# Transposes on two row halves, chunks normalised two ahead, head results and store parts in smaller pieces

## The diff under test

In L1's attention each transpose of 128 x 128 becomes two of 64 queries, one on each half of the rows, each half with a PSUM bank of its own, and TensorE waits for both banks to be empty before a tile. Chunk c + 2 instead of c + 1 is normalised ahead of chunk c's values and splits, in both QKV stages, and in L1's MLP after the fifth rounding; the first two chunks' statistics and norms alternate. L2's QKV stage splits Q and K before it adds the bias to the values, and stores each part once it is made. In L2's heads stage six of the eight memsets of K's rows of ones move from VectorE to GpSimd. The two loads of head results in L3's heads stage become eight, one for each head.

```diff
--- before.py
+++ after.py
@@ -811,15 +811,15 @@
 
     def dve_start(self, dve):
 
-        self.dve_stats(dve, 0)
-        self.dve_stats(dve, 1)
-        self.dve_norm(dve, 0)
+        for c in range(2):
+            self.dve_stats(dve, c)
+            self.dve_norm(dve, c)
 
     def dve_next(self, dve, c):
-        if c + 1 < NC:
-            self.dve_norm(dve, c + 1)
         if c + 2 < NC:
-            self.dve_stats(dve, c + 2)
+            self.dve_norm(dve, c + 2)
+        if c + 3 < NC:
+            self.dve_stats(dve, c + 3)
 
     def act_start(self, act):
         self.act_root(act, 0)
@@ -933,6 +933,7 @@
         @block.vector
         def _(dve):
             nt.dve_start(dve)
+            nt.dve_stats(dve, 2)
             dve.wait_ge(loaded, 96)
 
             def values(c):
@@ -990,7 +991,8 @@
 
         def place(part, t, half):
 
-            return pT[part][:, t // TC % 2, half * TC:(half + 1) * TC, (t % TC) * P:(t % TC + 1) * P]
+            at = (t % TC) * P + half * P // 2
+            return pT[part][:, t // TC % 2, :, at:at + P // 2]
 
         @block.sync
         def _(sp):
@@ -1009,14 +1011,16 @@
 
             def turn(t):
                 pe.wait_ge(exps, t + 1)
-                for half in range(2):
-                    if use[0] >= 2:
-                        pe.wait_ge(emptied, use[0] - 1)
-                    for i in range(TC):
-                        mm = pe.transpose(ring[use[0] % 2][:, i * P:(i + 1) * P],
-                                          prob[:, t % 2, (half * TC + i) * P:(half * TC + i + 1) * P], ident[:, :])
-                    mm.then_inc(filled, 1)
-                    use[0] += 1
+                if use[0] >= 2:
+                    pe.wait_ge(emptied, use[0])
+                for kk in range(TB):
+                    for half in range(2):
+                        r = slice(half * P // 2, (half + 1) * P // 2)
+                        mm = pe.transpose(ring[half][:, kk * P // 2:(kk + 1) * P // 2],
+                                          prob[r, t % 2, kk * P:(kk + 1) * P], ident[r, r])
+                        if kk == TB - 1:
+                            mm.then_inc(filled, 1)
+                use[0] += 2
 
             def mix(gr):
                 b = gr * TC // TB
@@ -1069,7 +1073,7 @@
             def empty(t):
                 for half in range(2):
                     dve.wait_ge(his, 2 * t + half + 1)
-                    dve.tensor_tensor(place(1, t, half), ring[use[0] % 2][:, :].rearrange("p (k q) -> p k q", k=TC),
+                    dve.tensor_tensor(place(1, t, half), ring[half][:, :].rearrange("p (k q) -> p k q", k=TB),
                                       place(0, t, half).bitcast(F32), ALU.subtract).then_inc(emptied, 1)
                     use[0] += 1
 
@@ -1106,7 +1110,7 @@
                     act.wait_ge(filled, use + 1)
                     if t % TC == 0 and half == 0 and t >= 2 * TC:
                         act.wait_ge(outs, (t // TC - 1) * KF)
-                    act.activation(place(0, t, half), ring[use % 2][:, :].rearrange("p (k q) -> p k q", k=TC),
+                    act.activation(place(0, t, half), ring[half][:, :].rearrange("p (k q) -> p k q", k=TB),
                                    ACT.Copy).then_inc(his, 1)
 
             for t in range(T + 1):
@@ -1186,8 +1190,11 @@
                     act.wait_ge(wloaded[q // 4], 16)
                     act.activation(hi, src, ACT.Copy).then_inc(whs, 1)
 
-            nt.act_start(act)
-            high(range(4))
+            nt.act_root(act, 0)
+            high(range(2))
+            nt.act_root(act, 1)
+            nt.act_scale(act, 0)
+            high(range(2, 4))
             for c in range(2, NC):
                 nt.act_root(act, c)
             high(range(4, 8))
@@ -1268,8 +1275,6 @@
             for c in range(2, NC):
                 nt.dve_stats(dve, c)
             for c in range(NC):
-                if c + 1 < NC:
-                    nt.dve_norm(dve, c + 1)
                 for j in range(F):
                     n = c * F + j
                     dve.wait_ge(upc, n + 1)
@@ -1278,6 +1283,8 @@
                     dve.tensor_copy(yp[0][:, c % 2, j, :], y[:, n % 4, :]).then_inc(yhs, 1)
                     if j == 2 and c + 1 < NC:
                         split(c + 1)
+                    if j == 4 and c + 2 < NC:
+                        nt.dve_norm(dve, c + 2)
                 if c >= 1:
                     residual(c - 1)
             residual(NC - 1)
@@ -1347,11 +1354,11 @@
                 store(n - 2)
             if n + 1 < self.N:
                 load_v(n + 1)
-            if n == self.PREFETCH:
-                for u in range(2):
-                    sp.wait_ge(self.stored[u], 16 * H)
-                for c in range(NC // B):
-                    self.side.sp_load(sp, c)
+            if 0 <= n - self.PREFETCH < NC // B * self.side.LOADS:
+                if n == self.PREFETCH:
+                    for u in range(2):
+                        sp.wait_ge(self.stored[u], 16 * H)
+                self.side.sp_load(sp, *divmod(n - self.PREFETCH, self.side.LOADS))
         for u in range(2):
             sp.wait_ge(self.stored[u], 16 * self.N)
 
@@ -1486,9 +1493,9 @@
         self.ob = s.ps("out")
         self.loaded = [s.sem(f"loaded{i}") for i in range(self.SLOTS)]
         self.stored = [s.sem(f"stored{i}") for i in range(2)]
-        (self.ones, self.constants, self.staged, self.rowsums, self.maxes, self.high, self.split, self.turned, self.shifted,
+        (self.ones, self.more_ones, self.constants, self.staged, self.rowsums, self.maxes, self.high, self.split, self.turned, self.shifted,
          self.scores, self.exps, self.mixed, self.ocopied) = (s.sem(n) for n in (
-             "k_ones", "v_constants", "v_staged", "row_scores", "maxima", "maxima_hi", "maxima_lo", "maxima_turned",
+             "k_ones", "k_more_ones", "v_constants", "v_staged", "row_scores", "maxima", "maxima_hi", "maxima_lo", "maxima_turned",
              "shift_in_stack", "scores", "exps", "mixed", "out_copied"))
         self.q, self.k = parts
 
@@ -1510,8 +1517,10 @@
         def load(m):
             u = m % self.SLOTS
             self.need(sp, self.scores, 4 * TB * (m - self.SLOTS + 1))
-            if m < self.SLOTS:
-                sp.wait_ge(self.ones, 2 * (m + 1))
+            if m == 0:
+                sp.wait_ge(self.ones, 2)
+            elif m < self.SLOTS:
+                sp.wait_ge(self.more_ones, 2 * m)
             for h in range(2):
                 n, r = 2 * m + h, 64 * h
                 sp.dma_start(self.Q[r:r + 2 * hd, u, :].bitcast(F32),
@@ -1616,9 +1625,8 @@
                         mix(mine, kk, phase)
 
     def dve_program(self, dve):
-        for u in range(self.SLOTS):
-            for h in range(2):
-                dve.memset(self.K[64 * h + 32:64 * h + 64, u, :].bitcast(F32), 1.0).then_inc(self.ones, 1)
+        for h in range(2):
+            dve.memset(self.K[64 * h + 32:64 * h + 64, 0, :].bitcast(F32), 1.0).then_inc(self.ones, 1)
         for m in self.TURNS:
             for k in range(TB):
                 mr, tr = self.ahead(m, k)
@@ -1664,6 +1672,10 @@
                                        ACT.Exp).then_inc(self.exps, 1)
 
     def pool_program(self, pool):
+        for u in range(1, self.SLOTS):
+            for h in range(2):
+                pool.memset(self.K[64 * h + 32:64 * h + 64, u, :].bitcast(F32), 1.0).then_inc(self.more_ones, 1)
+                pool.wait_ge(self.more_ones, 2 * (u - 1) + h + 1)
         for u in range(self.SLOTS):
             pool.memset(self.vs[:, u, :, :, :], 1.0 / self.vscale).then_inc(self.constants, 1)
         for m in range(self.N):
@@ -1698,11 +1710,10 @@
         def _(sp):
             for c in range(NC):
                 b, at = c * C // S, c * C % S
-                sp.wait_ge(his, (c + 1) * 4)
-                sp.wait_ge(los, (c + 1) * 4)
                 for n in range(4):
                     qk, m = divmod(n, KF)
-                    for part, src in enumerate((hi, lo)):
+                    for part, (src, made) in enumerate(((hi, his), (lo, los))):
+                        sp.wait_ge(made, c * 4 + n + 1)
                         h0 = b * H + m * (P // HD)
                         sp.dma_start(g["q2k2"][qk][h0:h0 + P // HD, part, :, at:at + C],
                                      src[:, c % 2, n, :].bitcast(F32)).then_inc(stored, 16)
@@ -1755,15 +1766,11 @@
         @block.vector
         def _(dve):
             nt.dve_start(dve)
+            nt.dve_stats(dve, 2)
             bv = br[:, 2:3 * D:3].rearrange("p (h d) -> p h d", h=H)
 
             def split(c):
                 b = c * C // S
-                for t in range(TC):
-                    dve.wait_ge(vs, c * 2 + t // 2 + 1)
-                    dve.tensor_tensor(V[:, b * H:(b + 1) * H, (c * TC + t) % TB, :],
-                                      bank[6 + t // 2][:, (t % 2) * D:(t % 2 + 1) * D].rearrange("p (h d) -> p h d", h=H),
```

(22 more changed lines are left out.)

## The program it belongs to

```python
# L1 (FiLM conditioned block, one head of width 256)
h = film(rmsnorm(x, norm1_w), cond, film1_w, film1_b)
Q, K, V = h @ q_w + q_b, h @ k_w + k_b, h @ v_w + v_b
attn = softmax(einsum('bnd,bmd->bnm', Q, K) * 256 ** -0.5)
x = x + (einsum('bnm,bmd->bnd', attn, V) @ proj_w + proj_b)
h = film(rmsnorm(x, norm2_w), cond, film2_w, film2_b)
x = x + gelu(h @ mlp_w1 + mlp_b1) @ mlp_w2 + mlp_b2      # width 1024 inside
# L2: conditioned layer norm, QKV for 16 heads of width 16, softmax attention, projection
# L3: layer norm, QKV for 16 heads of width 64 with a layer norm on q and k, softmax attention,
#     projection Wout, then a layer of 8 experts that each choose 256 tokens
```

## Baseline

| | before |
|---|---|
| median of 3 runs | 2238.98 us (2234.78 to 2239.5) |
| profiled execution's own time | 2234.31 us |
| its span | 2232.6 us |
| TensorE (PE) busy | 1870.3 us, 84% |
| VectorE (DVE) busy | 1482.7 us, 66% |
| ScalarE (ACT) busy | 1194.3 us, 53% |
| GpSimd (POOL) busy | 799.6 us, 36% |
| mean granted TensorE clock | 0.903 |

### Profiler output for the unedited kernel

How to read it: one execution, slowest core, us unless ns; L and a number is a source line. 1 busy time by engine, 2 the same in 40 slices (tenths; PEclk the granted TensorE clock), 3 DMA queues, 4 the chain that set the end, 5 groups by cost and what they waited for, 6 DMA issues and landing times. The chain is left out here.

```text
span 2232.6 us, 37253 instructions
## 1 busy us (share of the span) xinstructions
PE 1870.3 (84%) x14290; PEld 1191.7 (53%) x14290; DVE 1482.7 (66%) x2524; ACT 1194.3 (53%) x2050; POOL 799.6 (36%) x726
## 2 busy tenths in 40 slices
PE   6887589779657999998389949999999899994686
PEld 4665367568423333333267735555555455573586
DVE  5554444363338989992668848777777677746695
ACT  2332233232211868887166737777777677732563
POOL 3454340074003030000425534554444344404376
PEclk7999799989875989999689969999999999996798
DMA  5000100100133322110237874444445644325452
GB/s 140 1 1 0 43 8 1 41 1 1 38 113 85 91 43 51 42 32 22 70 104 250 255 211 104 108 106 107 107 107 114 165 108 108 86 86 151 133 145 45
DMA packets 195793, 191.14 MB, mean 86 GB/s; under 512 B 63968, under 2 KB 154464, under 8 KB 195360
## 3 DMA queue, kind: packets, MB, share of 16 engines
q1 hardware_dynamic: 192544, 184.56, 31.2%
q0 software_dynamic: 3072, 4.20, 1.1%
HBM read 121.07 MB, written 67.37 MB: 84 GB/s over the span
## 5 line engine op out<-in xcount | busy, mean ns | idle before, releaser
L1425 DVE TENSOR_REDUCE l3h_nmax<-l3h_score 128x1 f32<-128x1024 f32 x256 | 313.5, 1225 | 163.0 <-PE l3h_score L1368 162.9
L1459 POOL TENSOR_SCALAR l3h_prob<-l3h_prob,l3h_inv 128x1024 f32<-128x1024 f32 x256 | 287.2, 1122 | 346.5 <-DVE l3h_inv L1431 346.5
L1663 ACT ACTIVATE l2h_pT<-l2h_score 128x512 f32<-128x512 f32 x512 | 274.6, 598 | 95.5 <-PE l2h_score L1584 71.9
L1630 DVE TENSOR_REDUCE l2h_nm<-l2h_rowb 128x1 f32<-128x1024 f32 x256 | 302.4, 1218 | 25.5 <-PE l2h_rowb L1567 25.1
L1449 ACT ACTIVATE l3h_prob<-l3h_score,l3h_nmax 128x1024 f32<-128x1024 f32 x256 | 285.9, 1117 | 48.4 <-DVE l3h_nmax L1425 13.5
L1368 PE MATMUL l3h_score<-l3h_K,l3h_Q 64*128 64x512 f32 x1536 | 250.5, 431 | 33.9 <-DMA l3h_K<-l_k 32.1
L1391 PE MATMUL l3h_out<-l3h_pT,l3h_vs 128*64 128x512 f32 x1024 | 275.2, 618 | 0.0
L1368 PEld LDWEIGHTS l3h_score<-l3h_K,l3h_Q 64*128 64x128 f32 x1536 | 126.5, 187 | 246.2 <-issue 196.4
L1567 PE MATMUL l2h_rowb<-l2h_K,l2h_Q 48*128 48x512 f32 x512 | 195.6, 478 | 42.6 <-DMA l2h_K<-l_k 31.1
L1417 ACT ACTIVATE l3h_pT<-l3h_ring 128x512 f32<-128x512 f32 x256 | 152.8, 597 | 114.3 <-PE l3h_ring L1379 113.8
L1584 PE MATMUL l2h_score<-l2h_Q,l2h_K 50*128 50x512 f32 x512 | 193.5, 459 | 1.3
(11 more groups left out here) (427 smaller groups left out, 3960.8 us busy)
## 6 DMA issues: line engine op xcount, KB each, us to landing
l3h_Q<-l_q SPq DMA_DIRECT2D x128, 256.0 KB, 4.9
l3h_K<-l_k SPq DMA_DIRECT2D x128, 128.0 KB, 5.2
l_v<-l3qkv_v SPq DMA_DIRECT2D x16, 512.0 KB, 4.3
l_q<-l3qkv_hi SPq DMA_DIRECT2D x16, 512.0 KB, 5.1
l_q<-l3qkv_lo SPq DMA_DIRECT2D x16, 512.0 KB, 4.5
l_k<-l3qkv_hi SPq DMA_DIRECT2D x16, 512.0 KB, 3.5
l_k<-l3qkv_lo SPq DMA_DIRECT2D x16, 512.0 KB, 3.3
l3h_vs<-l_v SPq DMA_DIRECT2D x32, 256.0 KB, 3.1
```

Source lines behind the costliest of these rows:

```text
L1425: dve.tensor_reduce(self.nmax[:, t % 4:t % 4 + 1], self.score[t % 2][:, :], AX.X, ALU.max, negate=True).then_inc(self.maxes, 1)
L1459: pool.tensor_scalar(self.prob[:, q, :], self.prob[:, q, :], self.inv[:, q:q + 1], self.vscale, ALU.mult, ALU.mult).then_inc(self.scaled, 1)
L1630: dve.tensor_reduce(self.nm[:, mr % 2, at:at + 1], self.rowb[h][:, :], AX.X, ALU.max, negate=True).then_inc(self.maxes, 1)
L1663: act.activation(self.pT[:, g % 4, h, c * C:(c + 1) * C], self.score[v % 3][:, :], ACT.Exp).then_inc(self.exps, 1)
```

## Expected

Stages chained by barriers, with TensorE setting the pace inside those touched, so savings count nearly in full. Terms 22.7 + 8 + 9 + 9 + 1 + 9 + 4 = 63 us, cut to 50: 2189 us, range 2170 to 2210.

## On the chip

The kernel now needs 2.6% less time.

| | before | after |
|---|---|---|
| median of 4 runs | 2238.78 us (2234.78 to 2239.5) | 2178.1 us (2174.85 to 2188.41) |
| ratio | | 0.974, 95% interval 0.9704 to 0.9776 |
| profiled execution's own time | 2234.31 us | 2188.41 us |
| its span | 2232.6 us | 2186.4 us |
| TensorE busy | 1870.3 us | 1876.1 us |

The kernel became 60.7 us faster; the interval of the ratio stands for 50 to 66 us. TensorE's busy time hardly changed in sum: what the QKV stages saved (10.0 us, by a better clock) came back in L1's attention and in L2's heads. The rest of what went is idle time.

A forecast was written before the change was run, and what follows sets the result against it.

The forecast's parts named there:

- TensorE's idle time ahead of the transposes of normalised chunks: L1's and L2's QKV stages: normalising two chunks ahead removes two stalls of 4.8 us and two of 6.57 us, 22.7 us.
- half-clock work: L1's and L2's QKV stages: slow transposes and matmuls behind four stalls speed up, saving 8 us.
- L1's MLP: TensorE waits 28.6 us for norms, 11.0 at the start; 9 us of the other 17.6 were to go.
- L2's stores: End of L2's QKV stage: splitting before the values and storing each part at once starts stores 10 us earlier, gaining 9 us.
- the ones moved to GpSimd: Start of L2's heads: moving these memsets gains about 1 us, since the first scores still wait for a load.
- L3's head results: L3's heads: eight smaller transfers over eight heads hide a 10.5 us stop of the scores, gaining 9 us.
- The way to a slower kernel that was named: L3's heads: small transfers delay loads, each of 32 heads waits 2 us, giving 2253 us; slower had chance 0.02.
- the term for L1's transposes: L1's attention: the 64-row form gains 0.37 us on twelve tiles of sixteen, copies pacing group ends, 4 us in all.
- The cut for waits that come back: Whole kernel: some savings return as other waits, such as stores still running, so 63 us was lowered to 50.

## Review

### Why the prediction was right, and where a step of it missed

- **The main cause is TensorE's idle time ahead of the transposes of normalised chunks.** The prediction held that in L1's and L2's QKV stages the norm of a chunk stood on VectorE behind work that itself waited for TensorE, and that taking it two chunks ahead frees 22.7 us of idle time and 8 us of half-clock work. Measured: L1's QKV stage fell from 68.7 to 55.6 us (13.1) and L2's, to the start of its last product with V, from 75.0 to 57.0 us (18.0), 31.1 together against 30.7 forecast. TensorE's idle time in these two stretches fell by 21.1 us and its busy time by 10.0. With the norms ahead alone, the MLP's among them, the kernel took 2198.7 us instead of 2233.7, which is 35.0 of the 60.7 us. The half clock behind each wait was worth counting: L2's eight transposes fell from 1.94 to 1.04 us.
- **L1's MLP**: 9 us were forecast of 28.6 us of waiting, and the stage fell by 9.1 us, but not in the way forecast, so the near match is luck. Nothing was expected of the wait of 11.0 us at the start, and 9 us of the other 17.6. That wait fell by 5.8 us, to 5.2, as the second chunk's norm no longer stands behind the first chunk's split and the later statistics. The other two inside the stage, 8.8 and 2.0 us, fell to 4.8 and nothing, and a new one of 2.6 us for the gelu came up. The fourth, of 6.8 us, lies ahead of the stage's first transposes and fell to 5.0.
- **L2's stores**: 9 us for starting them earlier and 1 for the ones moved to GpSimd were forecast, and the way from the last product with V to the first scores fell from 31.7 to 19.3 us. With the stores put back to whole chunks alone it is 25.1 us: about 6 us come from storing part by part, and the rest from the splits standing ahead of the values. A chunk's stores are issued as soon as those of the chunk ahead have landed, and in the kernels with the norms ahead 41 to 43 us pass from the first chunk's first store to the last chunk's. So what counts is how early the first one starts: 24.2 us into the stage with the norms ahead alone, 15.5 with the splits ahead of the values as well, 10.3 with each part stored once it is made. With splits and stores changed alone the kernel took 2211.3 us instead of 2233.7. The ones on GpSimd were not tried by themselves. The next stage's first load is issued 2.1 us behind its first row of ones before and after, so the move starts that load no sooner; from that row to the first scores it took 9.4 to 10.4 us in the five traces without the move and 8.8 to 9.9 in the three with it, which neither shows the 1 us nor rules it out.
- **The two parts are not independent**, which the sum left out but did not need: the splits ahead of the values alone cut TensorE's waits for the norm from 6.57 to 2.3 us. In L2's QKV stage the norms alone save 17.3 us, the splits and stores 24.6, and both 30.4.
- **L3's head results**: one wait of 10.5 us for K was to become 9 us of gain by fetching in eight transfers of 512 KB instead of two of 2 MB. It became several waits of at most 1.1 us, 3.9 us in sum; the stage fell by 8.6 to 9.0 us, and that change alone made the kernel 6.0 us faster (ratio 0.9975, 0.996 to 0.999). The way to a slower kernel that was named, 2 us of waiting for each of the 32 heads from small transfers among the loads, did not come: such waits sum to 4.2 us in the changed kernel.
- **The step that failed is the term for L1's transposes**, forecast as 4 us gained because L3's form of 64 rows takes 0.66 us a tile where the old one takes 1.04. These are the lengths of the matmuls' rows, and such rows overlap their neighbours. From the start of a tile's transposes to the start of the matmul behind them it was 0.79 us and is 0.64: 0.15 us are gained, not 0.37. Most of this goes in the change of shape: the transposes start 0.32 us behind the last score's start instead of 0.24, and the second score matmul behind them follows the first by 0.34 us instead of 0.31. So a tile's period went from 3.62 to only 3.58 us. The weight loads show where: 16 of them now take 0.57 us where eight took 1.02, but they stand idle for 0.35 us ahead of each set and start together with the first transpose, where before they ran ahead of it. In L3's heads, where the scores use 64 rows too, the transposes' weights are loaded 0.2 us ahead of them. The Trainium skill, page "TensorEngine Tiling (Array Packing)", section "Key Properties", says that changing the tiling mode drains TensorE; these 0.35 us of the weight loads, absent before, agree with that.
- **What the new transposes cost**, which the forecast left out, is clock. Behind the wait ahead of the products with V, now 2.01 us instead of 1.64, the granted clock fell to its lower level of 1.2 GHz in ten of the twelve groups of the three kernels with the new transposes, against two of the twenty groups of the five kernels with the old ones, and a fall costs a group 1.6 us. The new transposes alone gave a ratio of 1.0019 (0.9996 to 1.0042): no gain, and 6.4 us more in the attention's trace. In the changed kernel the attention takes 4.7 us more than before.
- **The cut for waits that come back**: the terms gave 63 us, and I took 50. Measured are 60.7 us, near the plain sum, but this nearness is in part luck: the stages that the change speeds or slows come to 56.9 us in the traces, where L1's attention lost 4.7 us instead of gaining 4 and L2's tail gained 2.4 more than forecast, and the interval is 50 to 66 us. Of waits that come back the traces show 3.3 us in L1's QKV stage and 2.6 in the MLP. The profiled execution is only 46.2 us shorter; 12.0 us of what it lacks lie in L2's heads stage, which runs the same score and product instructions. In the first 79 us of that stage, for the changed kernel and for the changed kernel with L1's old transposes (columns: stretch, us, busy us of PE, PEld, DVE, ACT and POOL with their instructions, granted clock, DMA share, GB/s):

```profile
630.20:709.20 79.00, 73.17 (x292) 28.03 (x292) 59.97 (x55) 26.80 (x50) 20.32 (x19) 0.53 0.26 59
```

```profile
627.70:706.70 79.00, 72.64 (x414) 28.72 (x414) 72.51 (x68) 38.18 (x71) 20.54 (x20) 0.74 0.31 69
```

The granted clock was 0.53 in one and 0.74 in the other, with TensorE busy for 73 of 79 us in both; the first did 292 matmuls in that time and the second 414. The same stage then took 406.3 and 395.0 us, and 394.3 us before; in the five other kernels' traces it took 391.6 to 399.9 us. So most of this part belongs to the execution and not to the change. The other runs of the changed kernel, 2174.85 to 2180.6 us, lie 8 to 14 us below the profiled one.

### What to carry to other kernels

When TensorE waits for a small step on another engine, look at what stands ahead of that step in the engine's own order: here 1.4 us of norm waited behind splits or casts that waited for TensorE itself, and moving it ahead freed several times its length. Gains that remove the same wait do not add up, so take each stage's idle time as the most that all of them can bring. A transpose of another shape is to be priced among its neighbours, from its start to the start of the matmul behind it: the length of its row overlaps the next, and what it costs inside a stage of one shape leaves out the change of shape. Where transfers follow each other without a pause, the start of the first one sets the end of the last.

### What the runs showed of the hardware that was not expected

- Going from matmuls on 128 rows to transposes on 64 rows left the weight loads idle for 0.35 us each time, and the transposes start 0.32 us behind the last matmul's start instead of 0.24. On the way back the next scores show no idle time of that kind.
- The clock fell in L1's attention behind waits of 2.01 us in the kernels with the new transposes, but not behind each: it stayed up in the third group of the changed kernel and in the second of that kernel with its stores by whole chunks. With waits of 1.64 us and the old transposes it stayed at 1.00 in the middle of the stage. In the last group it also fell behind a wait of 1.57 us in the two kernels with the norms ahead and the old transposes, so the wait alone does not decide it; what does was not settled.
- At the start of L2's heads the clock stayed at 1.2 GHz for 42 us after the first scores in six of the eight traces, for 55 us in one and for 74 us in the changed kernel's, with TensorE busy for 86% of the 42 us and 92% of the 74. The Trainium skill, page "TensorE: Matmul & The Clock Gate", section "What's actually happening", has activity release the clock; here the release came at very different times for the same instructions, and no run shows why.
- In the changed kernel a chunk's eight stores of 256 KB took 13.6 to 13.8 us from one chunk's first store to the next's, from the second chunk on (15.4 us for the first), longer than TensorE's 13.2 us for a chunk: with the idle time gone, the stores have become the longest step of L2's QKV stage.
